# A graph network's attention batches through two row buffers, with the setup and the parts between stages in chunks

### What is the reference?

```
x0 = x
for l in 0, 1:                                       # CGConv
    z   = concat(x[dst], x[src])
    m   = sigmoid(z @ Wf + bf) * softplus(z @ Ws + bs)
    x   = relu(x + segment_sum(m, dst))
x1 = layer_norm(x + x0)
h = x1
for l in 0, 1:                                       # GATConv, one head
    xl    = h @ W                                    # self loops are added; their edge
    alpha = leaky_relu(xl[src]@a_s + xl[dst]@a_d + (edge_attr @ We)@a_e)   # attribute is the mean
    p     = exp(alpha - segment_max(alpha, dst)) / segment_sum(...)
    h     = batch_norm(segment_sum(p * xl[src], dst) + bias)
    h     = relu(h) if l == 0 else h
out = layer_norm(h + x1)
```

### What does the change do?

- `gat_edges`: two buffers `buf[0]`, `buf[1]` of rows of 65 words (`TW = C + 1`). POOL's gathers for batch b wait for the sums of batch b − 2; for the first two batches they follow the spreading of the targets' parts one group behind. The scan is cut into `scores`, `segment_max`, `carries`, `differences` and `factors`, and that of batch b + 1 is placed inside the sums of batch b, after the iterations 1, 3, 4, 5 and 6 (5, 6, 7, 8, 8 in the last but one). Turning and spreading run two batches ahead; a batch −1 turns batch 1 and scans batch 0. The inner hardware loop over iterations is written out; `wsw` is doubled.
- `setup`: the ten weights that the projection needs are loaded first, with a semaphore of their own, then the attributes of two pairs of chunks, then the other 26 weights; `neigh` takes 6 transfers. Products and reductions become, for a pair of chunks, 16 multiply-adds for each of two layers. Each pair is stored when it is done, and its batches are gathered and turned while DVE computes the next pair.
- The blank fill of `xl_table` is gone, since all its words are used.
- `cg_finish` and `gat_finish` work in four chunks of 32, 32, 24 and 10 blocks, with the norm as a class `LayerNorm` that overlaps DVE and ACT by chunks; relus go to ACT. In `gat_finish` the column sums are matmuls with a matrix of ones, 13 units of up to 512 columns into one bank, and then a reduction over its eight blocks; bias and mean are one shift; POOL adds beta to x1. x and x1 are loaded at the stage's start or after the first chunks, and stores go by chunk; that of x1 is waited for in the next stage.

```diff
-TW = 2 * C
+TW = C + 1
+CHUNKS = ((0, 32), (32, 64), (64, 88), (88, NB))
...
-                for l in range(2):
-                    nc.vector.tensor_tensor(prod, ea[c % 2], vb[:, l, :].unsqueeze(1).broadcast_to([P, P, D]), ALU.mult).then_inc(s_prod, 1)
-                    v.wait_ge(s_prod, done + 1)
-                    nc.vector.tensor_reduce(rows[:, c, AE + l * P:AE + (l + 1) * P], prod, AX.X, ALU.add).then_inc(s_red, 1)
+                for d in range(D):
+                    for l in range(2):
+                        to = rows[:, c0:c1, AE + l * P:AE + (l + 1) * P]
+                        from_ = ea[duo % 2][:, 0:c1 - c0, :, d]
+                        wait(v, s_part, duo * TERMS + 2 * d + l - 1)
+                            nc.vector.scalar_tensor_tensor(to, from_, vb[:, l, d:d + 1], to, ALU.mult, ALU.add).then_inc(s_part, 1)
...
-            if layer == 0:
-                sp.dma_start(k.xl_table.rearrange("(b p) c -> p b c", p=P)[:, :, C + 1:TW],
-                             k.blank[:, 0:TW - C - 1].unsqueeze(1).broadcast_to([P, NB, TW - C - 1])).then_inc(s_blank, 16)
...
-    buf = k.big[:, 0:P * TW].rearrange("p (s c) -> p s c", c=TW)
+    buf = [k.big[:, i * P * TW:(i + 1) * P * TW].rearrange("p (s c) -> p s c", c=TW) for i in range(2)]
-                        wait(pool, e_m, (b - 1) * BGROUPS + (s // GROUP + 1))
+                        if isinstance(b, int) and b < 2:
+                            wait(pool, a_X, b * BGROUPS + s // GROUP - 1)
+                        else:
+                            wait(pool, e_m, (b - 2) * BGROUPS + (s // GROUP + 1))
-                v.wait_ge(s_done, b + 1)
-                pipelined(v, BIT, sums)
+                if not begins(b):
+                    rescale(b)
+                if not ends(b):
+                    near_copy(b + 1, link)
+                if not begins(b):
+                    v.wait_ge(s_done, b + 1)
+                for it in range(BIT + 1):
+                    sums(it, it == 0, it == BIT)
+                    if not ends(b):
+                        after = dict(zip(("scores", "max", "carries", "differences", "factors"), (5, 6, 7, BIT, BIT) if late(b) else (1, 3, 4, 5, 6)))
+                        if it == after["scores"]:
+                            scores(b + 1, 1 - p, turn + p, link)
...
+            def column_sums(bank, t, ready):
+                for i, (b0, b1) in enumerate(CHUNKS):
+                    pe.wait_ge(ready, i + 1)
+                    units = [(u, min(u + OCT, b1)) for u in range(b0, b1, OCT)]
+                    for u0, u1 in reversed(units):
+                        end = nc.tensor.matmul(bank[:, 0:(u1 - u0) * C], k.ones_sq[:, :], t[:, u0:u1, :].rearrange("p b c -> p (b c)"),
+                                               start=u1 == CHUNKS[0][1], stop=u0 == CHUNKS[last][0])
...
```

More of the change, by code:

```diff
@@ L204, in setup @@
     off = k.work[:, 128:128 + CH]
+    first = k.work[:, 146:146 + CH]
     ones_bf = k.work[:, 144:145].bitcast(BF16)[:, 0:1]
@@ L791, in cg_finish @@
     n = f"cgf{layer}_"
-    s_x, s_ch, s_in, s_out, s_st = (k.sem(n + c) for c in ("x", "chain", "act_in", "act_out", "store"))
-    sq = k.big[:, 0:NB * C].rearrange("p (b c) -> p b c", c=C)
+    s_blank, s_x, s_sum, s_pos = (k.sem(n + c) for c in ("blank", "x", "sum", "positive"))
+    a = k.node_a
+    x_again = k.big[:, 0:NB * C].rearrange("p (b c) -> p b c", c=C)
+    norm = LayerNorm(k, n, k.node_b) if layer else None
     with nc.Block() as block:
@@ new lines, in _, with residual @@
+            nc.vector.memset(x_again[:, NB - 1, :], 0.0).then_inc(s_blank, 1)
+            for i in range(len(CHUNKS)):
+                add(i)
+            def residual(i):
+                b0, b1 = CHUNKS[i]
+                if i == 0:
+                    v.wait_ge(s_x, 32)
+                v.wait_ge(s_sum, i + 1)
+                nc.vector.scalar_tensor_tensor(a[:, b0:b1, :], a[:, b0:b1, :], 0.0, x_again[:, b0:b1, :], ALU.max, ALU.add).then_inc(s_pos, 1)
+                v.wait_ge(s_pos, i + 1)
@@ L824, with _ @@
-CG_LN_LINKS = 8
+            norm.scalar(act)
+        @block.sync
+        def _(sp):
+            k.clear_old(sp)
+            if layer == 1:
+                sp.wait_ge(s_blank, 1)
+                load_nodes(sp, x_again, x, s_x)
+                for i, (b0, b1) in enumerate(CHUNKS):
+                    sp.wait_ge(norm.s_done, i + 1)
+                    sp.dma_start(k.x1_dram.rearrange("(b p) c -> p b c", p=P)[:, b0:b1, :], a[:, b0:b1, :]).then_inc(k.x1_kept, 16)
 def gat_tables(k, layer):
@@ L986, in ends, with begins, late, spreads @@
         return isinstance(b, int) and b == NBATCH - 1
+    def begins(b):
+        return isinstance(b, int) and b < 0
+    def late(b):
+        return isinstance(b, int) and b == NBATCH - 2
+    def spreads(b):
+        return not isinstance(b, int) or b + 2 < NBATCH
     with nc.Block() as block:
@@ L1252, in gat_finish @@
     n = f"gat{layer}_f_"
-    s_ch, s_in, s_aout, s_mm, s_x, s_st = (k.sem(n + x) for x in ("chain", "act_in", "act_out", "colsum", "x1", "store"))
+    s_ch, s_fill, s_sum, s_cent, s_sq, s_sqsum, s_var, s_std, s_y, s_x, s_xb, s_res, s_st = (
+        k.sem(n + x) for x in ("chain", "fill", "colsum", "centred", "squared", "sqsum", "var", "std", "scaled", "x1", "x1_beta", "residual", "store"))
     sq = k.big[:, 0:NB * C].rearrange("p (b c) -> p b c", c=C)
     selfw, den = k.node_col[:, 0, :], k.node_col[:, 1, :]
-    psums = k.work[:, 0:C]
-    mean = k.work[:, C:2 * C]
+    total = k.work[:, 0:C]
+    shift = k.work[:, C:2 * C]
     std = k.work[:, 2 * C:3 * C]
@@ L1299, in _, with residual @@
                 return
[L1300 to L1302 removed]
+            def residual(i):
+                link(nc.vector.tensor_tensor(chunk(a, i), chunk(a, i), over_nodes(std, i), ALU.mult))
+                if i == 0:
+                    v.wait_ge(s_xb, 1)
+                link(nc.vector.tensor_tensor(chunk(a, i), chunk(a, i), chunk(k.node_b, i), ALU.add))
+            norm.vector(v, residual)
@@ new lines, in _ @@
+            act.wait_ge(s_var, 1)
+            nc.scalar.activation(std, std, ACT.Sqrt).then_inc(s_std, 1)
+            if layer == 0:
+                for i in range(len(CHUNKS)):
+                    act.wait_ge(s_y, i + 1)
+                    nc.scalar.activation(chunk(a, i), chunk(a, i), ACT.Relu)
+            else:
+                norm.scalar(act)
+        if layer == 1:
+            @block.gpsimd
+            def _(pool):
+                pool.wait_ge(s_x, 16)
+                nc.gpsimd.tensor_tensor(k.node_b, k.node_b, beta.unsqueeze(1).broadcast_to([P, NB, C]), ALU.add).then_inc(s_xb, 1)
```

499 lines of the change are left out of this document (310 added, 189 removed).

### Where does the old version spend its time?

One profiled execution on the slowest core, in us unless ns is written; L12 is line 12 of the kernel. 1 busy time (PEld: TensorE's weight loads), 2 busy tenths in 40 slices (PEclk: granted clock), 3 DMA queues, 4 the chain that ended last, 5 costly groups with the idle time before them and its releaser, 6 DMA issues. The chain is left out here.

```text
span 11484.9 us, 139086 instructions
## 1 busy us (share of the span) xinstructions
PE 5327.8 (46%) x26859; PEld 4417.1 (38%) x26860; DVE 4744.6 (41%) x13904; ACT 2987.2 (26%) x8193; POOL 6589.0 (57%) x6800
## 2 busy tenths in 40 slices
PE   2666666666666666665133333333423333333333
PEld 1454544544545454554133333333412332332332
DVE  6444444544445444444133333333433233333336
ACT  1333333333333333332011111111201111111112
POOL 0666666665666666663555555555434555655551
PEclk6777777777777777776555555555555555555555
DMA  3322222222222222222222222222112222222221
GB/s 114 77 66 66 66 67 65 66 66 74 65 66 66 67 66 66 66 66 63 64 60 56 59 60 57 58 59 59 42 47 56 59 60 55 61 59 56 59 60 33
DMA packets 447387, 717.29 MB, mean 62 GB/s; under 512 B 192550, under 2 KB 230170, under 8 KB 445659
## 3 DMA queue, kind: packets, MB, share of 16 engines
q0 software_dynamic: 214032, 440.06, 15.7%
q1 hardware_dynamic: 227996, 262.21, 8.1%
q10 hardware_dynamic: 5193, 13.44, 0.3%
HBM read 682.39 MB, written 32.79 MB: 62 GB/s over the span
## 5 line engine op out<-in xcount | busy, mean ns | idle before, releaser
L1023 POOL DMA_INDIRECT big<-xl_table,idx_stage x3328 | 3210.7, 965 | 2314.8 <-ACT msg L1182 1333.3
L645 POOL DMA_INDIRECT big<-q_table,idx_stage x3328 | 3333.1, 1002 | 1586.6 <-issue 952.2
L1236 PE MATMUL bank<-msg,onehot 128*128 128x66 f32 x6656 | 1645.4, 418 | 1992.5 <-issue 1302.4
L1236 PEld LDWEIGHTS bank<-msg,onehot 128*128 128x128 f32 x6656 | 1507.0, 325 | 1997.8 <-issue 1480.2
L1144 DVE TENSOR_TENSOR wide<-wide,bank 128x66 f32 x3328 | 742.2, 223 | 2574.3 <-issue 1620.8
L745 PEld LDWEIGHTS bank<-big,wide 128*128 128x128 f32 x6656 | 1204.7, 247 | 1146.4 <-issue 1145.6
L745 PE MATMUL bank<-big,wide 128*128 x6656 | 1251.0, 333 | 541.2 <-issue 509.2
L742 PE MATMUL bank<-big,ident 128*128 128x512 f32 x1664 | 1210.4, 812 | 627.2 <-DMA big<-q_table,idx_stage 479.0
L755 PE MATMUL bank<-msg,onehot 128*128 128x67 f32 (+1 forms) x6656 | 1113.0, 309 | 621.1 <-issue 605.0
L755 PEld LDWEIGHTS bank<-msg,onehot 128*128 128x128 f32 x6656 | 1082.3, 237 | 644.3 <-issue 635.2
L540 DVE TENSOR_TENSOR onehot<-iota,dst_rel 128x512 f32<-128x512 f32 x1664 | 1145.5, 689 | 183.0 <-issue 176.4
(11 more groups left out here) (210 smaller groups left out, 3044.5 us busy)
## 6 DMA issues: line engine op xcount, KB each, us to landing
wide<-rel_rows SPq DMA_DIRECT2D x416, 256.0 KB
big<-rel_rows SPq DMA_DIRECT2D x416, 256.0 KB
big<-q_table,idx_stage POOLq DMA_INDIRECT x3328
big<-xl_table,idx_stage POOLq DMA_INDIRECT x3328
big<-in_edge_attr ACTq DMA_DIRECT2D x12, 1024.0 KB, 4.8
q_table<-wide SPq DMA_DIRECT2D x12, 1024.0 KB, 5.2
xl_table<-big SPq DMA_DIRECT2D x12, 520.0 KB, 5.1
edge_rows<-big SPq DMA_DIRECT2D x1, 3341.0 KB, 11.9
```

What stands on the lines that cost most here:

```text
L645: pool.indirect_dma_start(out=ring[:, u, s % GROUP, :], out_offset=None, in_=k.q_table, in_offset=bass.IndirectOffsetOnAxis(ap=k.idx_stage ...
L1023: pool.indirect_dma_start(out=buf[:, s, :], out_offset=None, in_=k.xl_table, in_offset=bass.IndirectOffsetOnAxis(ap=k.idx_stage[:, s:s + 1 ...
L1236: last_one = nc.tensor.matmul(sum_bank[c % UNROLL][:, i * P:i * P + C + 2], k.onehot[:, c % UNROLL, i, :], k.msg[:, c % UNROLL, i, 0:C + 2 ...
```

### How long did it take before?

| | us |
|---|---|
| median of three runs | 11495.45 (11491.0 to 11498.5) |
| profiled execution, its own time | 11486.86 |
| span of the profiled execution | 11484.9 |
| PE, DVE, ACT, POOL busy | 5327.8, 4744.6, 2987.2, 6589.0 |

### What happened to the run time?

The edit saved 4.8% of the run time.

The changed kernel takes 10945.41 us (median of eight runs, 10934.94 to 10956.09), the kernel before 11493.92 in eight runs (11483.66 to 11504.64): a ratio of 0.9523, interval 0.9512 to 0.9533. Forecast were 11,140 and a range of 10,850 to 11,420. So it is faster, as forecast, but by 548 us instead of 354: the sum fell short by a third.

The account below looks back on a forecast made before the run. No engine is full; attention layers lose time to POOL's pause in the scan and slow issue beside gathers. From 11486.9 us, 225 in attention layers and 131 elsewhere are taken, 8.6 added: 11,140 us, range 10,850 to 11,420.

Parts of the forecast that it names:

- 523 + 11T: Time of an attention layer in us, T being one steady batch of 128 gathers: 2767 at T = 204, for 2880 before.
- Outside the attention layers: Setup, blank transfer and finishes: 54 + 19 + 27 + 3 + 6 + 22 = 131 us less.
- the upper bound of T: Attention layers: a steady batch stays at 216.6 us, nothing gained, as the sums stretch by what the scan took.
- the middle: Attention layers: a steady batch of 204 us, taken between 191.5 and 216.6; 225 us less for two layers.
- the rival in which the scan hides entirely: Attention layers: POOL's pace is the bound, a batch about 192 us, 489 less for two layers, kernel 10,875 us; chance 0.22.
- The slower rival: Attention layers: each scan instruction amid gathers waits 0.51 us like an add, a batch 230 us, kernel 11,712 us; chance 0.08.
- The shorter rows: Attention gathers: rows of 65 words for 128 costed at nothing; a rival had them free the issue, 10,195 us, chance 0.03.
- Setup: Stage before the layers: 190 us for 243.8, 54 less, from earlier weights, strided multiply-adds at 0.56 us and overlapped batches.
- gathered while the next pair is computed: Setup: storing and gathering overlap the computing, so of 56.3 us only DVE's share (about 13) and a tail (13) remain.
- Finishes: Attention finishes: first 82 us for 83.5, taken as 6 less; last 115 for 136.9, 22 less.
- the price of a block: Attention finishes: PE takes 2.08 us per block of 512 columns at the 1.2 GHz level, 25.5 us a sum.
- The blank transfer: First convolution layer: a table fill ahead of the relative positions' rows goes, its first one-hot comes earlier; 19 us less.

### Why was the prediction right or wrong?

**The direction and the mechanism were right.** POOL's standstill in the scan was what an attention layer could lose, and it went; 523 + 11T holds with 516 for 523. Outside the attention layers 103 us for 131 is closer than its parts: 27 us less than forecast in the setup and 24 more in the attention finishes nearly cancel, and that was luck.

**The step that failed: the upper bound of T, and with it the middle.** "Where the sums stretch by what the scan took" supposed that the sums' 197 us are work queued on DVE. They are 128 gathers of 1.28 us and some 30 us of pauses; an instruction more on DVE, ACT or PE costs at most some 0.02 us. The scan is such work and came at next to nothing, and the pause of 24.48 became one of 4.88. The row nearest to this was the convolution stage, 1.496 us a gather; 1.53 came out. That is the rival in which the scan hides entirely (T about 192), and I gave it 0.22; its reason, that POOL's pace is the bound, is half of the account, as some 30 us of pauses stay. At T = 195.6 the same sum, 2674.6 a layer, would have forecast 410 for two layers where 429.5 were measured.

**The slower rival fell** for the same reason: 65.0 us of issue waits ahead of 128 adds are no price of 0.51 us per instruction. They are stretches in which the engine does not get on, however many instructions it has. The shorter rows left a gather at 963 ns for 965, as costed (no run has them alone); half of a gather's rows changes nothing in the batch either.

**Setup: gain 27 for 54.** Two terms were right: the multiply-adds start 16.59/30 = 0.55 us apart for 0.56, and the weights came 18 us earlier. The Trainium skill's rule on strides ("SBUF — State Buffer", section "Door 1: The DMA port swizzle"), that each access to a new 16-byte line pays, agrees with 0.55 us; without a penalty it would have been 0.40. No run has the same instructions on contiguous words, so that the stride is the cause is not shown. The step that failed is "gathered while the next pair is computed". DVE waited 32.3 us for gathered batches, mostly behind gathers that were held while multiply-adds ran (4.7 with a gap for them); the parts took 152 us with all batch work in between, for 131. And they began at 54.5 instead of 46, because DVE then waited 11.33 us for the neighbours.

A rule that spoke against this step stands in the Trainium skill, "SBUF — State Buffer", section "Who interferes with whom": DVE and POOL share a second pair of SBUF ports, as an exclusive lock, and a DVE instruction with two SBUF inputs contends with a POOL instruction that reads SBUF. The trace agrees in that a gather of 0.95 us, which takes its row numbers from SBUF, took up to 14.80 beside multiply-adds with two inputs there. It goes further than one instruction's lock: the gathers that were held did not get in between multiply-adds that follow each other, and ended about a microsecond after the last of them. POOL's add held DVE for 9.48 us as well, at an instruction with one input; that the add was the cause is shown by the run in which DVE does it.

**Finishes: 22 and 30 for 6 and 22.** The step that failed is the price of a block: I put PE at the 1.2 GHz level all through, 2.08 us a block. The clock granted in the first finish was 0.72 of 2.4 GHz in the mean, and in the second sum of the last one 13 blocks followed without a gap in 13.50 us, 1.04 each in the mean. The windows view of that sum, in two stretches:

```profile
10875.40:10880.90 5.50, 5.47 (x7) 2.38 (x8) 2.90 (x4) 5.20 (x4) 0.00 (x0) 0.50 1.11 218
10881.00:10889.00 8.00, 7.93 (x20) 3.27 (x19) 0.03 (x1) 0.00 (x0) 3.26 (x1) 1.00 0.48 93
```

The granted clock was 0.50 in the first 5.5 us after PE's pause of 5.57, and then 1.00, the 2.4 GHz level, with matmuls one behind the other in both. A block took 1.71 us at the one and 0.86 at the other, so 2.08 was too high even for the lower level. The first finish was 61.7 us, the 60 that I had worked out for a clock that rises. The last one would have gained some 5 us more but for the POOL add. The second convolution's finish (25 for 27) and the first (2 for 3) came as forecast.

**The blank transfer** went as described. The timeline of the first one-hot of the changed kernel, for the earlier trace rows:

```profile
263.10 0.47 DVE L698 TENSOR_SCALAR wide<-wide,iota_col 128x512 f32<-128x512 bf16 x1
```

It is 6.9 us after the stage's start, as in the second layer; 13 of 19 us came, in a stage whose length differs by up to 15 us in the same eleven traces. Not forecast were 3.7 us in each `gat_tables`: there the store of packed rows of 260 bytes lands in 8.3 us, where the padded ones took 5.2. No run shows that one is the cause of the other.

### What carries over to other kernels?

Ask of a stage that streams by gathers what makes the issuing engine stop: here the number of gathers and the pauses set the batch, and small work on other engines is nearly free as long as it stands where it doesn't stop the stream. A second buffer doesn't do that by itself if slots come free only by the work that stops; the work has to be moved inside. And look for POOL transfers beside long runs of DVE instructions that read two tensors, and for long POOL instructions beside DVE's chain: give POOL a gap, or the work to DVE.

### What did the runs show of the hardware that was not expected?

- Some 8 to 10 us into a run of gathers the issue of PE and DVE falls off (23 matmuls in 17 us after 36 in 7.9; 36 in 70 us in a longer run), and it comes back some 3 us after the last gather has ended (ACT's row at 6683.50, POOL's pause from 6680.1). Rows per gather, other transfers and the number of instructions change the batch that results by at most 1.5 us. What causes it stays open: no run here tells, and a truly slower pace of gathers was not tried.
- The granted clock was 0.72 in the mean in the first attention finish, whose column sums PE now does (0.50 before, with four small matmuls), and 0.50 in the attention layers on both sides of it.
- A POOL gather was held for 14.8 us by DVE multiply-adds, and a DVE instruction over 64 elements a partition for 9.5 us by a POOL add; with a gap, and with the add on DVE, they took 0.94 to 1.18 and 0.20.
